# A graph network on one core: 110 of 400 edge columns placed by GpSimd, and the router's slot search moved between turns of a gather

### What does this kernel compute?

```python
def _sage_mean(h, src, dst, W_self, W_neigh, b, n_nodes):
    msg = h[src]
    agg = jax.ops.segment_sum(msg, dst, num_segments=n_nodes)
    deg = jax.ops.segment_sum(jnp.ones_like(dst, dtype=h.dtype), dst, num_segments=n_nodes)
    h_neigh = agg / jnp.clip(deg, 1.0)[:, None]
    return h @ W_self.T + h_neigh @ W_neigh.T + b
...
wx = x * w
out1 = jax.nn.relu(_sage_mean(wx, src, dst, W_self1, W_neigh1, b1, n)) + wx
out2 = jax.nn.relu(_sage_mean(out1, src, dst, W_self2, W_neigh2, b2, n)) + out1
...
x = x + _L0_gnn_ref(_layernorm(x, axis=-1), src, dst, ...)
x = x + _L0_ffn_ref(...)
x = x + _L1_gnn_ref(...)
x = x + _L1_ffn_ref(..., L1_ffn_edge_index)[0]
```

### What does the change do?

It has three parts. (1) The last 110 of the graph's 400 edge columns are no longer placed by one-hot products: `find_slots` keeps their two values (source, place) and their cell number, GpSimd writes them with 110 indirect DMAs of 125 rows of 8 bytes to a table in DRAM that was zeroed before, and after the 290 remaining steps the table, loaded back, is added to the grid's two results. (2) In the graph's `find_slots` TensorE adds up the 25 shares as they come, in 25 matmuls of 125 x 400 in fp32 with the identity; the reduction on VectorE is gone there. The one-hot rows are fp16. (3) The router's `find_slots` (with its reduction) is cut into six pieces that VectorE does between turns of the first `gather_sum`, after turns 2, 5, 8, 11, 14 and 17; its scratch lies in the room of `x`, which is loaded anew (26 x 256 fp32 per partition) when the slots are there. The router's 256 placing steps move from the first `gather_sum` to the second.

```diff
@@ -66,6 +66,7 @@
 GRAPH_CHUNKS = chunks_of(GRAPH_EDGES)
 ROUTER_CHUNKS = chunks_of(ROUTER_EDGES)
 
+WRITTEN = 110
 SIDE_STEPS = 10
 SIDE_LEAD = 3
 assert SIDE_STEPS * (GRAPH_CHUNKS // RING) >= ROUTER_EDGES[1]
@@ -243,7 +246,7 @@
                                         start=False, stop=False)
         ins.then_inc(self.c.placed.sem, 1)
 
-    def finish(self, dve, v, gi, out):
+    def finish(self, dve, v, gi, out, written=None):
 
         nv, chunks, grid = self.nc.vector, self.chunks, self.grid
 
@@ -255,6 +258,10 @@
         v.do(nv.tensor_scalar(gi[:, 0:chunks], gi[:, 0:chunks], 255, None, ALU.bitwise_and))
         v.did(nv.memset(out.place[:, chunks:chunks + RING], -1.0))
         v.do(nv.tensor_scalar(out.place[:, 0:chunks], gi[:, 0:chunks], -1.0, None, ALU.add))
+        if written is not None:
+            dve.wait_ge(self.c.loaded.sem, self.c.loaded.base)
+            v.did(nv.tensor_tensor(out.src[:, 0:chunks], out.src[:, 0:chunks], written[:, :, 0], ALU.add))
+            v.did(nv.tensor_tensor(out.place[:, 0:chunks], out.place[:, 0:chunks], written[:, :, 1], ALU.add))
 
     def end(self):
         c = self.c
...
+class Finding:
...
+    PIECES = 6
+
+    def __init__(self, nc, c, placing, out, tensors, banks):
+        self.nc, self.c, self.placing, self.out = nc, c, placing, out
+        self.di, self.si, self.hi, self.slot, self.ti, self.tj, self.oh, self.pre, self.tot, self.toti, self.begun = tensors
+        E, J, chunks = placing.E, placing.J, placing.chunks
+        self.basep, self.ahead = banks[:, 0, 0:64], banks[0:1, 0, 64:64 + chunks]
+        self.slotp = banks[0:E, 1, 0:J] if banks.shape[1] > 1 else None
+        self.counts_at, self.prefix_at, self.loaded_at = c.totals.base + 1, c.prefixes.base + 1, c.loaded.base + 32
+
...
+    def vector(self, dve, v, piece):
+        nc, c, placing, out, nv = self.nc, self.c, self.placing, self.out, self.nc.vector
...
+        if piece == 0:
...
+            dve.wait_ge(c.loaded.sem, self.loaded_at)
             v.did(nv.tensor_scalar(ti[:, :], di[:, :], 7, None, ALU.arith_shift_right))
             v.do(nv.tensor_scalar(tj[:, :], di[:, :], P - 1, None, ALU.bitwise_and))
             v.did(nv.tensor_copy(hi[:, :], ti[:, :]))
-            v.do(nv.tensor_scalar(field[:, 0, 0:J], tj[:, :], 1.0, None, ALU.add))
+            if placing.pair is not None:
+                v.did(nv.tensor_copy(placing.pair[:, :, 0], si[:, n:J]))
+                v.did(nv.tensor_scalar(placing.pair[:, :, 1], tj[:, n:J], 1.0, None, ALU.add))
+            v.do(nv.tensor_scalar(field[:, 0, 0:n], tj[:, 0:n], 1.0, None, ALU.add))
             v.did(nv.tensor_scalar(tj[:, :], si[:, :], 7, None, ALU.bitwise_and))
             v.do(nv.tensor_scalar(ti[:, :], si[:, :], 3, None, ALU.arith_shift_right))
-            v.did(nv.tensor_copy(field[:, 1, 0:J], ti[:, :]))
+            v.did(nv.tensor_copy(field[:, 1, 0:n], ti[:, 0:n]))
+            v.do(nv.scalar_tensor_tensor(field[:, 0, 0:n], tj[:, 0:n], 256.0, field[:, 0, 0:n], ALU.mult, ALU.add))
             v.do(nv.tensor_tensor(oh3, mid(hi[:, :], BUCKETS), last(c.iota[0:E, 0:BUCKETS], J), ALU.is_equal))
+        if piece == 1:
             v.do(nv.tensor_tensor_scan(pre[:, :], oh[:, :], c.zero[0:E, 0:1].broadcast_to([E, BUCKETS * J]), 0.0, ALU.add, ALU.add))
...
-
-            dve.wait_ge(c.prefixes.sem, prefix_at)
+        if piece == 2:
+            basep = self.basep
+            dve.wait_ge(c.prefixes.sem, self.prefix_at)
...
-
-            with dve.Fori(0, BUCKETS // 5) as i:
-                v.enter(i, 5, BUCKETS // 5)
-                for u in range(5):
-                    b = bass.ds((i * 5 + u) * J, J)
-                    v.did(nv.scalar_tensor_tensor(oh[:, b], pre[:, b], tot[0:E, 6, bass.ds(i * 5 + u, 1)], oh[:, b], ALU.add, ALU.mult))
-                v.leave()
-            v.wait()
-            v.do(nv.tensor_reduce(slot[:, :], oh[:, :].rearrange("p (b j) -> p j b", b=BUCKETS), AX.X, ALU.add))
-            v.do(nv.tensor_copy(ti[:, :], slot[:, :]))
...
+        if piece == 3:
+            self.shares_at = v.at + v.n
+            for b in range(BUCKETS):
+                at = slice(b * J, b * J + J)
+                v.did(nv.scalar_tensor_tensor(pre[:, at], pre[:, at], tot[0:E, 6, b:b + 1], oh[:, at], ALU.add, ALU.mult))
...
-            dve.wait_ge(c.prefixes.sem, prefix_at + 1)
-            v.did(nv.tensor_scalar(out.tile[:, QUAD:QUAD + chunks], ahead[:, 0:chunks], -1.0, None, ALU.add))
+        if piece == 4:
+            if self.slotp is None:
+                v.wait()
+                v.do(nv.tensor_reduce(slot[:, :], pre[:, :].rearrange("p (b j) -> p j b", b=BUCKETS), AX.X, ALU.add))
+                v.do(nv.tensor_copy(ti[:, :], slot[:, :]))
+            else:
+                dve.wait_ge(c.prefixes.sem, self.prefix_at + 1)
+                v.do(nv.tensor_copy(ti[:, :], self.slotp))
+            self.searched = v.at + v.n
+            v.do(nv.tensor_scalar(tj[:, :], ti[:, :], P - 1, None, ALU.bitwise_and))
+            v.did(nv.tensor_copy(spot[:, 0, 0:n], tj[:, 0:n]))
+            v.do(nv.tensor_scalar(ti[:, :], ti[:, :], 7, None, ALU.arith_shift_right))
+            v.did(nv.tensor_copy(spot[:, 1, 0:n], ti[:, 0:n]))
+            if placing.pair is not None:
+                v.did(nv.scalar_tensor_tensor(placing.cell[:, :], tj[:, n:J], float(chunks), ti[:, n:J], ALU.mult, ALU.add))
+        if piece == 5:
+            dve.wait_ge(c.prefixes.sem, self.prefix_at + (1 if self.slotp is None else 2))
+            v.did(nv.tensor_scalar(out.tile[:, QUAD:QUAD + chunks], self.ahead, -1.0, None, ALU.add))
+
+    def bases(self, pe):
+        nc, c, E = self.nc, self.c, self.placing.E
+        pe.wait_ge(c.totals.sem, self.counts_at)
+        nc.tensor.matmul(self.basep[:, 0:BUCKETS], c.lower[0:E, :], self.tot[0:E, 1, 0:BUCKETS], start=True, stop=True)
+        nc.tensor.matmul(self.basep[:, 32:32 + BUCKETS], c.ones[0:E, :], self.tot[0:E, 1, 0:BUCKETS], start=True,
+                         stop=True).then_inc(c.prefixes.sem, 1)
+
+    def slots(self, pe):
+        nc, c, E, J = self.nc, self.c, self.placing.E, self.placing.J
+        for b in range(BUCKETS):
+
+            pe.wait_ge(c.dve_step.sem, self.shares_at + b + 1)
+            ins = nc.tensor.matmul(self.slotp, c.ident[0:E, 0:E], self.pre[:, b * J:b * J + J], start=(b == 0), stop=(b == BUCKETS - 1))
+        ins.then_inc(c.prefixes.sem, 1)
+
+    def begins(self, pe):
+        nc, c = self.nc, self.c
+        pe.wait_ge(c.totals.sem, self.counts_at + 1)
+        nc.tensor.matmul(self.ahead, c.ones[0:BUCKETS, 0:1], self.begun[:, :], start=True, stop=True).then_inc(c.prefixes.sem, 1)
+
+    def end(self):
...
+        nc.sbuf_tensor(f"oh_{chunks}", [E, BUCKETS * J], F16) as oh,
...
+def find_slots(nc, c, dst, src, placing, out, spots_dram, behind=()):
...
+            cells = spots_dram.rearrange("(p k) f -> p (k f)", p=P)
+            wide = cells.shape[1]
+            for at in range(0, wide, P):
+                n = min(P, wide - at)
+                sp.dma_start(cells[:, at:at + n], c.zero[:, 0:n]).then_inc(c.stored.sem, 16)
+            sp.wait_ge(c.loaded.sem, finding.loaded_at)
+            sp.wait_ge(c.stored.sem, stored_at + 16 * -(-wide // P))
+            c.stored.base += 16 * -(-wide // P)
+
+        @block.vector
+        def _(dve):
+            v = Steps(dve, c.dve_step)
+            for piece in range(Finding.PIECES):
+                finding.vector(dve, v, piece)
             v.end()
...
+            finding.bases(pe)
+            finding.slots(pe)
+            finding.begins(pe)
...
+        c.loaded.base += 16
+
+        @block.gpsimd
+        def _(pool):
+            for j in range(WRITTEN):
+                nc.gpsimd.indirect_dma_start(
+                    out=spots_dram, out_offset=bass.IndirectOffsetOnAxis(ap=placing.cell[:, j:j + 1], axis=0),
+                    in_=placing.pair[:, j, :], in_offset=None).then_inc(c.scattered, 16)
+
+        @block.sync
+        def _(sp):
+            sp.wait_ge(c.scattered, 16 * WRITTEN)
+            sp.dma_start(written[:, :, :], spots_dram.rearrange("(p k) f -> p k f", p=P)).then_inc(c.loaded.sem, 16)
+            sp.wait_ge(c.loaded.sem, c.loaded.base)
+
         placing.begin(grid)
         n = placing.SLOTS
         groups = placing.steps // n
@@ -398,7 +502,7 @@
             with dve.Fori(T, groups) as i:
                 for u in range(n):
                     placing.vector_step(dve, i, n, u)
-            placing.finish(dve, v, gi, out)
+            placing.finish(dve, v, gi, out, written)
             v.end()
 
...
@@ -687,18 +795,33 @@
                 onehot(u, u)
             v.did(nv.memset(acc[:, :, :], 0.0))
             v.wait()
-            with dve.Fori(0, turns) as i:
-                v.enter(i, 0, turns)
-                tiles = tiles_of(nc, mybir.EngineType.DVE, slots, i * RING, RING)
-                for u in range(RING):
-                    add(i * RING + u, u, tiles[u])
```

(177 more changed lines are left out.)

6 lines of the change are left out of this document (removed).

### What does the profiler show before the change?

How to read it: one execution, slowest core, us unless ns; L and a number is a source line. 1 busy time by engine, 2 the same in 40 slices (tenths; PEclk the granted TensorE clock), 3 DMA queues, 4 the chain that set the end, 5 groups by cost and what they waited for, 6 DMA issues and landing times. The chain is left out here.

```text
span 3538.0 us, 56485 instructions
## 1 busy us (share of the span) xinstructions
PE 2629.4 (74%) x11553; PEld 1805.8 (51%) x11554; DVE 2506.5 (71%) x8772; ACT 945.7 (27%) x2739; POOL 1926.7 (54%) x2025
## 2 busy tenths in 40 slices
PE   0993477777677777789777887876878885488888
PEld 0221344444443434354556666665666664477777
DVE  8998777777655555479567777766676666677777
ACT  0993333333200000011133333324111112222224
POOL 0000577777377777500027777764777774177773
PEclk9997799999777787699888888877888887599999
DMA  1000333333433333500013444442333334111123
GB/s 69 0 0 3 115 107 107 106 106 107 89 106 106 105 106 106 96 0 0 1 62 110 111 111 111 111 88 68 108 107 107 107 107 71 31 41 37 26 13 77
DMA packets 120535, 268.92 MB, mean 76 GB/s; under 512 B 37738, under 2 KB 63140, under 8 KB 119972
## 3 DMA queue, kind: packets, MB, share of 16 engines
q0 software_dynamic: 89088, 229.12, 26.2%
q1 hardware_dynamic: 31268, 37.70, 3.2%
HBM read 245.57 MB, written 21.13 MB: 75 GB/s over the span
## 5 line engine op out<-in xcount | busy, mean ns | idle before, releaser
L663 POOL DMA_INDIRECT g<-table_dram,graph_src x832 | 790.5, 950 | 682.3 <-SPq L641 429.5
L723 PE MATMUL sum<-g,oh 128*128 128x257 f32 x1664 | 656.5, 491 | 286.4 <-issue 89.4
L1111 PE MATMUL sum<-g,oh 128*128 128x260 f32 (+1 forms) x1664 | 568.7, 501 | 217.6 <-DVE oh L1038 109.0
L682 DVE TENSOR_TENSOR acc<-acc,sum 128x257 f32 x832 | 352.5, 424 | 381.0 <-PE sum L723 359.9
L723 PEld LDWEIGHTS sum<-g,oh 128*128 128x128 f32 x1664 | 305.4, 223 | 577.5 <-issue 270.3
L1111 PEld LDWEIGHTS sum<-g,oh 128*128 128x128 f32 x1664 | 393.7, 248 | 335.4 <-DVE oh L1038 133.0
L987 POOL DMA_INDIRECT g<-heads_dram,graph_src x416 | 404.7, 973 | 131.9 <-issue 90.2
L987 POOL DMA_INDIRECT g<-head_dram,graph_src x416 | 403.7, 971 | 131.2 <-issue 97.2
L1006 DVE TENSOR_TENSOR acc<-acc,sum 128x260 f32 (+1 forms) x832 | 352.7, 424 | 31.4 <-PE sum L1111 10.7
L1154 POOL DMA_INDIRECT g<-router_dram,router_src x288 | 272.4, 946 | 99.0 <-issue 77.3
L1087 PEld LDWEIGHTS look<-edm,ohT 128*128 128x128 f32 x1664 | 247.8, 215 | 33.7 <-issue 14.4
(11 more groups left out here) (395 smaller groups left out, 4085.7 us busy)
## 6 DMA issues: line engine op xcount, KB each, us to landing
g<-table_dram,graph_src POOLq DMA_INDIRECT x832, 2.8
table_dram<-table SPq DMA_DIRECT2D x26, 260.0 KB, 2.3
g<-heads_dram,graph_src POOLq DMA_INDIRECT x416, 2.8
g<-head_dram,graph_src POOLq DMA_INDIRECT x416, 2.8
g<-router_dram,router_src POOLq DMA_INDIRECT x288, 2.3
w<-in_w SPq DMA_DIRECT2D x8, 512.0 KB
heads_dram<-table SPq DMA_DIRECT2D x13, 272.0 KB, 2.2
head_dram<-table SPq DMA_DIRECT2D x13, 261.0 KB, 2.5
```

The source lines that it names most:

```text
L663: nc.gpsimd.indirect_dma_start(out=g[:, k % RING, :], out_offset=None, in_=c.dram, in_offset=bass.IndirectOffsetOnAxis(ap=slots.src[:, k:k ...
L682: nv.tensor_tensor(at, at, total[:, u % 4, 0:W], ALU.add).then_inc(c.added.sem, 1)
L723: nc.tensor.matmul(total[:, u % 4, 0:W], oh[:, u, :], g[:, u, 0:W], start=True, stop=True).then_inc(c.summed.sem, 1)
L1111: nc.tensor.matmul(total[:, u, 0:W], oh[:, k % RING, :], g[:, k % RING, 0:W], start=True, stop=True).then_inc(c.summed.sem, 1)
```

### How long did it take before?

| | before |
|---|---|
| median of 3 runs | 3541.52 us (3538.92 to 3544.32) |
| the profiled execution's own time | 3539.96 us |
| its span in the trace | 3538.0 us |
| mean granted clock of TensorE | 0.853 of full speed |
| TensorE matmul busy | 2629.4 us, 74% |
| VectorE busy | 2506.5 us, 71% |
| ScalarE busy | 945.7 us, 27% |
| GpSimd busy | 1926.7 us, 54% |

### What did the forecast say?

Placing was taken as paced by VectorE and ScalarE, with scatters hidden, and the first gather as having VectorE slack. Terms -59 + 3 - 11 - 53 + 12 = -108 us gave 3434 us, range 3400 to 3485 us.

### Faster or slower?

Faster: a run takes 2.3% less time than it did.

| | before | after |
|---|---|---|
| median | 3540.22 us (3538.22 to 3544.32, 4 runs) | 3461.43 us (3457.48 to 3462.05, 4 runs) |
| ratio | | 0.9773, 95% interval 0.9761 to 0.9785 |
| profiled execution, its span | 3539.96 us, 3538.0 us | 3462.05 us, 3460.3 us |
| TensorE, VectorE, ScalarE busy | 74%, 71%, 27% | 75%, 70%, 26% |
| GpSimd busy | 1926.7 us, 54% | 2085.0 us, 60% |

A forecast was written before the change was run, and what follows sets the result against it.

The forecast's parts named there:

- The placing steps take 0.54 us each: Placing of the graph's edges: 290 steps instead of 400, 0.54 us each, take 157 us, 59 us less.
- The 110 scatters go at the gathers' pace: Placing of the graph's edges: GpSimd's 110 scatters at 1.25 us each take 138 us, hidden beside the placing steps.
- 59 - 3 = 56 us: Graph's placing: 59 us saved by fewer steps, about 3 us added by zeroing, extra values and final additions.
- its upper end: Range up to 3485 us: in part, scatters over 2 us each or a slowed second gather; both fully, about 3630 us.
- Its other half: Second gather, clock 0.76 and not 0.95: placing steps slow each gather by a third of a microsecond, 140 us in all.
- The graph's search saves 11 us: Graph's slot search: the 16.9 us reduction goes, TensorE adds the shares, about 5 us of tail stay; 11 us saved.
- The router's search leaves 53 us of the serial path: Ahead of the first gather: the router's search and its load leave the serial path, 53 us less.
- Its pieces cost 12 us in the first gather: First gather: router-search pieces of up to 13 us can stall TensorE, mostly covered by the ring; 12 us with x's reload.
- Moving the placing steps from the first gather to the second cancels: Both gathers: each runs at 1.25 us per gather with or without placing steps, so moving them should about cancel.

### Why was the prediction right in its direction and 27 us too low?

The main cause of the measured 79 us is that two pieces of serial work went away in part: the router's search left its 54 us block, for a price of 24 us in the first gather, and 110 of 400 placing steps went to GpSimd, which shortened the placing by 35 us. With the search put back alone the kernel took 3487.06 us, with the scatters alone taken out 3495.45 us, against 3461.43 us for the whole change. Corrected for the kernel before, which took 3545.24 us alongside those two and 3540.22 us alongside the change, that is 24 and 33 us, each with several us of noise; by the traces it is 30 and 35 us. The other 13 us are the graph's search, by the trace alone: no run took that part back.

The prediction was 3434 us, 108 us less than before, in a range of 3400 to 3485 us. The measured time lies in the range, but two terms of the sum failed, both to the same side. Step by step:

- *The placing steps take 0.54 us each, 290 of them 157 us.* Right, also with the scatters beside them: they ran from 75.0 us and their results stood at 231.9 us.
- *The 110 scatters go at the gathers' pace, 1.25 us each, take 138 us and stay hidden beside the steps.* This step failed. A scatter of 125 rows of 8 bytes took 1.58 us from one to the next, all of them 174 us, another 4.4 us passed until the table was back, and VectorE idled 21.9 us for it. Of the 0.33 us more, 0.24 us is a longer instruction, 1.19 instead of 0.95 us, seen also where VectorE was idle. Beside the placing steps the mean was 1.24 us (120.14 us for 97), and two gaps of 2.4 and 2.3 us came on top. With 100 scatters and 300 steps the kernel took 3449.15 us and the placing ended 15 us earlier. So the end of the scatters, and not the end of the steps, closed the stage: 35 us gained instead of the forecast 59 - 3 = 56 us. This is in part the way by which the prediction saw its upper end come about: scatters of over 2 us each that leave no gain in the placing. Its other half, a second gather slowed by the placing steps at a clock of 0.76, did not happen: with the steps in it the stage had a granted clock of 0.96 and took 520.3 us.
- *The graph's search saves 11 us, with a tail of 5 us on TensorE.* Right: 12.8 us saved, a wait of 5.93 us for TensorE. The 2 us more are small work for the tiles' starts that stood behind the reduction and now falls into this wait: 5.5 us lay between the reduction and the first placing step before, 3.3 us between the wait and that step after.
- *The router's search leaves 53 us of the serial path.* Right: 54.1 us between the two traces.
- *Its pieces cost 12 us in the first gather, by stalls of TensorE behind VectorE's absence, mostly covered by the ring of 16 buffers, and by the reload of x.* The size and the mechanism failed: the first gather got 24.1 us longer. The three gather instructions beside VectorE's comparison, scan and shares took 7.42, 13.47 and 5.63 us instead of 0.95 us, 23.7 us too much together. All three stood beside VectorE instructions that read two tensors from SBUF. With the second operand of the comparison and the scan read from PSUM, both as long as before, two of the three went back to 0.95 us, the stage lost 16.5 us and the kernel took 3440.76 us. That shows the cause for these two; for the third, under the shares, it is inferred from the same pattern. The ring covered VectorE's absence wholly: there GpSimd issued a gather each 1.25 us all through the 13.48 us of the scan. The reload of x was in that run too, and its excess of 7.6 us over 520.5 us is that of the one gather instruction under the shares, 8.40 - 0.95 = 7.45 us, so the reload cost nothing that shows.
- *Moving the placing steps from the first gather to the second cancels.* Right, and the reason is more than an equal pace. GpSimd's own sequence, an instruction of 0.95 us and a gap of 0.30 us, makes 416 x 1.25 = 520 us. In the trace before that was the length of the first stage and 3 us less than that of the second, where GpSimd's instructions were 2.5 us longer in sum (396.51 instead of 394.01 us). The gap is 0.30 us whether the profile puts it down to TensorE's sums or to nothing, so it is no wait for TensorE. With the search put back in its own block, one stage had a granted clock of 0.75 and no placing steps, the other 0.97 and the steps: they took 520.5 and 520.4 us. A stage so bound has slack for VectorE and TensorE and none for GpSimd, so the 24 us made the stage 24 us longer.

The two missed terms, 21 us in the placing and 12 us in the gather, less 3 us gained elsewhere (2 us in the graph's search, 1 us in the block that went away), are 30 us. That is the forecast of 108 us less the 78 us between the two traces. By the medians the difference was 29 us too large and the time 27 us too low, as the median before was 3541.52 us for the prediction and 3540.22 us with one run more.

The Trainium skill, page "SBUF — State Buffer", section "Who interferes with whom", says that VectorE and GpSimd share one pair of SBUF ports and that a VectorE instruction with two SBUF inputs contends with a GpSimd instruction that reads SBUF. Its section "SBUF: two separate sides" says that whichever of the two starts first has the pair for its whole instruction while the other blocks. The trace agrees: 13.47 us for a gather beside a scan of 13.49 us, and 0.95 us with one of the operands in PSUM. Under the 25 shares, though, one gather was held for 5.63 us, far longer than one instruction of 0.40 us. The section "Who interferes with whom" also says that `tensor_reduce` never contends on trn2; the gathers beside the reduction of 10.88 us kept 0.95 us. It reports a probe in which `tensor_tensor` did not stall a DMA of GpSimd and infers why. Here, with indirect DMAs whose row numbers lie in SBUF, it did: 7.42 us beside a `tensor_tensor` of 6.82 us; for such DMAs the measurement decides.

What stays open: why a scatter's instruction takes 0.24 us more than a gather's. The number of bytes, of rows and the direction all differ, and no run took them apart. Whether the 0.05 us more beside the placing steps and the two gaps come from VectorE isn't shown either. The hold under the 25 shares was 5.63, 6.43, 6.42 and 8.40 us in the four runs with the search in the gather; why three gathers got through before it in the changed kernel, and a fourth was then held over many of the short instructions, no run shows. The two remedies, 100 columns instead of 110 and the operand in PSUM, were not run together.

### What carries over to other kernels?

Before work is put beside a gather, take the pitch of the engine that issues it, instruction and gap together (here 0.95 + 0.30 us), times their number: if that is the stage's length, all other engines have slack and that one has none. Here work for VectorE was free in such a stage as long as it did not read two tensors from SBUF, in one long instruction or in many short ones back to back; with one operand in PSUM, and for a reduction with a single input, it cost nothing. Size a kind of transfer not yet in the kernel from its own rows, not from a relative: the scatter's 1.58 us for the gather's 1.25 us turned a hidden 138 us into the 174 us that ended the stage. Then split the work so that both sides end together: with 10 columns fewer for GpSimd the placing was 15 us shorter.

### What did the runs show of the hardware that I had not expected?

- A single VectorE instruction with two SBUF tensors held one indirect DMA instruction of GpSimd for 13.47 us, nearly its whole 13.49 us, while it let the DMAs pass at 0.95 us when the second operand, a broadcast zero, lay in PSUM; its own duration was the same (13.49 and 13.48 us).
- 25 such instructions of 0.40 us back to back held one too, though not from the first on: gather instructions of 5.63 to 8.40 us within a stretch of 10 us.
- The fp16 one-hots of the placing steps, on VectorE at the same time, left the gathers at 0.95 us (393.91 us for 416 in the second gather); the scatters took 1.24 us beside them and 1.19 us without.
